# First attention of a four-layer graph network: mask conversions spread over the whole chunk, choice, spread, rows and counts placed anew

## The chip, the cores and the metric

The program runs on the 8 cores of one Trainium2 chip. In the stage that is changed every core does the whole work by itself. The metric is the device time in microseconds (us) of the slowest core, as the median of several runs.

## What is computed

Four layers follow one another. The first is a graph attention over 4096 nodes with 128 features:

```python
h = inlayer2 @ W.T + b
f1 = h @ w1 + b1
f2 = h @ w2 + b2
logits = f1[:, None] + f2[None, :]
bias_mat = NEG_BIG * (1.0 - (adj_mat > 0).astype(jnp.float32))
coefs = jax.nn.softmax(jax.nn.leaky_relu(logits, 0.01) + bias_mat, axis=-1)
vals = coefs @ inlayer
...
x = x + _L0_gnn_ref(_layernorm(x, axis=-1), ..., adj, ...)
```

A mixture of experts, a second graph attention and a self-attention with a feed-forward part follow; the change doesn't touch them.

## The kernel before, in words

`stage_gat` does the first attention with keys on the partitions. The 4096 queries are cut into 8 chunks c of 512 columns (`CW`), the 4096 keys into 32 tiles j of 128 rows (`NT`). A unit is one key tile of one chunk, 128x512 values, so there are 256 units (`U`), numbered u = 32c + j. One unit passes through four engines:

- logit (VectorE, L408) writes the unit into one of 8 slots of `gat_logits` (`LS`); it waits until the exponential of the unit 8 earlier has read the slot.
- mask adds 0 or a large negative number from the bf16 mask `gat_nm`. GpSimd does it (L370), but VectorE does it for every unit with u % 16 = 15 (L416, `on_dve`).
- exp (ScalarE, L468) writes one of 6 slots of `gat_probs` (`PSL`); it waits for the values of the unit 6 earlier.
- values (TensorE, L511) multiplies it with the node features into `gat_po`.

The masks come from the int32 adjacency in memory. SyncE issues a read of 512 KB for each two key tiles (L558) into one of four slots; one VectorE instruction of 128x1024, the **conversion** (`to_mask`, L565), turns it into bf16. A chunk has 16. Two mask buffers alternate by chunk, so chunk c+1's masks are converted while chunk c is attended.

A softmax needs a bound on each query's largest logit. It comes from **counts** (TensorE, L479: masks times a bucket code, 16 steps a chunk, 8 matmuls each, into the single buffer `gat_pc`), then the **choice** (VectorE, L390 to L399: a chain of small operations), the **spread** (TensorE, L492: 8 + 8 matmuls that lay two vectors along rows, into `gat_pr` and `gat_pl`), the **rows** (ScalarE, L460: a copy of one of them to SBUF), **alone** (TensorE, L500, a third vector) and **alone_out** (VectorE, L423, its copy). The first logit of a chunk waits for the rows. **finish** (TensorE L519, then VectorE L428 and L432) closes a chunk, **stats** (L96) prepares the next layer norm.

Each engine works its instructions in order. The order is written out by `chunk_plan`: each step has a position in units, chunk c's are shifted by 32c, the list is sorted by position (ties in the order of appending), and each engine takes its own steps from it. Logit j stands at j - 4, exp j at j, values j at j + 4. Positions are no times: an engine goes on as soon as its semaphores allow. The conversions of chunk 0 are made in the stage ahead.

Of the kernel before, what the change touches and what calls it, by code (L numbers as in the profile page):

```python
# [24 lines left out]
NT = N // P  # L25
# [275 lines left out]
def stage_gat(k, g, adjT):  # L301
# [3 lines left out]
    PJ = GAT_PAIR  # L305
    QN = NT // PJ
# [3 lines left out]
    LEAD = 4  # L310
    U = NC * NT
    STATS = 8
    with ExitStack() as ctx:
        NM = g.masks
        L = k.sb(ctx, "gat_logits", [P, LS, CW], F32)
# [12 lines left out]
        converted, counted, chosen, spread = g.converted, k.sem("gat_counted"), k.sem("gat_chosen"), k.sem("gat_spread")  # L328
        rows_in, alone_in, steps, rsteps = k.sem("gat_rows_in"), k.sem("gat_alone_in"), k.sem("gat_steps"), k.sem("gat_rsteps")
        logits, masked_pool, masked_dve = k.sem("gat_logits_done"), k.sem("gat_masked_pool"), k.sem("gat_masked_dve")  # L330
        probs, used, out_done, out_moved = k.sem("gat_probs_done"), k.sem("gat_probs_used"), k.sem("gat_out"), k.sem("gat_out_moved")

        def on_dve(u):

            return u % DVE_MASKS == DVE_MASKS - 1

        def dve_masks(u):

            return u // DVE_MASKS

        def chunk_plan(c):

            plan = []
            for j in range(NT):
                plan += [(j - LEAD, "logit", c, j), (j - LEAD + 3.0, "mask", c, j), (j, "exp", c, j), (j + LAG, "values", c, j)]
            plan += [(NT - 1 + LAG + 0.3, "finish", c, 0)]
            plan += [(NT - 1 + LAG + STATS, "stats", c, 0)]
            step = (NT - 8.0) / QN
            for q in range(QN):
                plan += [(-NT + q * step, "convert", c, q), (-NT + (q + 1.2) * step, "count", c, q)]  # L350
            plan += [(-7.0, "choose", c, 0), (-6.8, "spread", c, 0), (-5.6, "rows", c, 0), (-4.6, "alone", c, 0), (-3.4, "alone_out", c, 0)]
            return [(at_ + c * NT, *rest) for at_, *rest in plan]

        plan = sorted((p for c in range(NC) for p in chunk_plan(c)), key=lambda p: p[0])
        plan = [p[1:] for p in plan]

        with nc.Block() as block:
            @block.sync
            def _(sp):
                for n in range(QN, NC * QN):  # L360
                    g.read_adj(sp, adjT, n)
# [10 lines left out]
            @block.vector  # L372
            def _(dve):
                def convert(c, q):

                    if c == 0:
                        return
                    if c >= 2:
                        dve.wait_ge(masked_pool, (c - 1) * NT - dve_masks((c - 1) * NT))
                    g.to_mask(dve, c * QN + q)  # L380

                def choose(c):

                    ch = Chain(dve, steps, c, 6)
                    f1 = g.fcol[:, 0, c * CT:(c + 1) * CT]
                    count, F, z, M = (m4[:, i] for i in range(4))
                    dve.wait_ge(counted, (c + 1) * QN)
                    if c >= 1:
                        dve.wait_ge(spread, 2 * c)
                    ch.link(dve.tensor_tensor(above[:], pc[:], g.none[:].unsqueeze(1).broadcast_to([P, CT, BUCKETS]), ALU.is_gt))  # L390
                    ch.link(dve.tensor_reduce(count, above[:], AX.X, ALU.add))
                    ch.link(dve.tensor_scalar(F, count, g.grid[:, 0:1], g.grid[:, 1:2], ALU.mult, ALU.add))
                    ch.link(dve.tensor_tensor(z, F, f1, ALU.add))
                    ch.link(dve.scalar_tensor_tensor(out=M, in0=z, scalar=SLOPE, in1=z, op0=ALU.mult, op1=ALU.max))
                    dve.tensor_scalar(ecol[:], count, 0.5, None, ALU.is_lt).then_inc(chosen, 1)
                    dve.tensor_tensor(z, f1, M, ALU.subtract).then_inc(chosen, 1)
                    dve.scalar_tensor_tensor(out=F, in0=f1, scalar=SLOPE, in1=M, op0=ALU.mult, op1=ALU.subtract).then_inc(chosen, 1)
                    dve.wait_ge(chosen, 3 * c + 1)
                    dve.tensor_copy(k.lone[:, c * CT:(c + 1) * CT], ecol[:]).then_inc(steps, 1)  # L399

                def logit(c, j):

                    u = c * NT + j
                    if j == 0:
                        dve.wait_ge(rows_in, c + 1)
                    if u >= LS:
                        dve.wait_ge(probs, u + 1 - LS)
                    dve.scalar_tensor_tensor(out=L[:, u % LS], in0=pr[:, c % 2], scalar=g.f2s[:, 1, j:j + 1], in1=R[:, c % 2],  # L408
                                             op0=ALU.add, op1=ALU.max).then_inc(logits, 1)

                def mask(c, j):

                    u = c * NT + j
                    if on_dve(u):
                        dve.wait_ge(logits, u + 1)
                        dve.tensor_tensor(L[:, u % LS], L[:, u % LS], NM[:, c % 2, j], ALU.add).then_inc(masked_dve, 1)  # L416

                def alone_out(c):

                    dve.wait_ge(spread, 2 * c + 2)  # L420
                    if c >= 2:
                        dve.wait_ge(out_done, c - 1)
                    dve.tensor_copy(erow[:, c % 2], pl[0:1]).then_inc(alone_in, 1)  # L423

                def finish(c):

                    dve.wait_ge(out_done, c + 1)
                    dve.reciprocal(rd[:], po[:, c % 2, :, D]).then_inc(rsteps, 1)  # L428
                    dve.wait_ge(rsteps, c + 1)
                    for t in range(CT):  # L430
                        xt = k.X[:, c * CT + t]
                        dve.scalar_tensor_tensor(out=xt, in0=po[:, c % 2, t, 0:D], scalar=rd[:, t:t + 1], in1=xt,  # L432
                                                 op0=ALU.mult, op1=ALU.add).then_inc(out_moved, 1)

                for what, c, i in plan:
                    if what == "logit":
                        logit(c, i)
                    elif what == "mask":
                        mask(c, i)
                    elif what == "convert":  # L440
                        convert(c, i)
                    elif what == "choose":
                        choose(c)
                    elif what == "alone_out":
                        alone_out(c)
                    elif what == "finish":
                        finish(c)
                    elif what == "stats":
                        dve.wait_ge(out_moved, (c + 1) * CT)
                        k.tile_stats(dve, range(c * CT, (c + 1) * CT))  # L450
# [118 lines left out]
class Graph:  # L569
# [3 lines left out]
    QN = 4 * CT  # L573
# [36 lines left out]
def build(nc, a, out):  # L610

    with ExitStack() as top:
        k = Core(nc, top)
        k.lone = k.sb(top, "lone", [P, NT], BF16)
        stage_constants(k, a["x"])
        with ExitStack() as ctx:
            g = Gat(k, ctx)
            stage_gat_vectors(k, g, a)
            stage_gat(k, g, a["adjT"])
        with ExitStack() as mid:  # L620
            gm = Graph(k, mid)
            with ExitStack() as ctx:
                gm.stage_first(k, ctx)
                Y = k.sb(ctx, "moe_Y", [P, NT, D], F32)
                YT = k.sb(ctx, "moe_YT", [P, N], F32)
                stage_moe(k, gm, a, Y, YT)
            stage_graph_attention(k, gm, a)
        with ExitStack() as ctx:
            SX = k.sb(ctx, "sa_SX", [P, OT_N, D], F32)
            MIX = k.sb(ctx, "sa_MIX", [P, OT_N, D], F32)  # L630
            stage_self_attention(k, a, SX, MIX)
            stage_feed_forward(k, a, SX, MIX)
        stored = k.sem("stored")
        with nc.Block() as block:
            @block.sync
            def _(sp):
                sp.dma_start(out.rearrange("(t p) f -> p t f", p=P), k.X[:, 0::CORES]).then_inc(stored, 16)
                sp.wait_ge(stored, 16)
# [1504 lines left out]
```

## Time and profile before

| what | us |
|---|---|
| median of 3 runs | 1909.02 (1907.84 to 1941.88) |
| the profiled execution | 1914.3 |
| span of its slowest core, core 6 | 1912.1 |
| spans of the others | 1891.3 (core 3) to 1906.5 |
| busy on core 6 over the span: PE / DVE / ACT / POOL | 1648.3 / 1462.5 / 1059.3 / 1054.1 |

The profile's engines: PE is TensorE's matmuls, PEld its weight loads, DVE VectorE, ACT ScalarE, POOL GpSimd, SP SyncE. All rows are of core 6 unless a group says otherwise. `stage_gat` takes about the stretch from 64.7 to 473 us of the span. An instruction's start in a timeline is when it was taken up; a duration includes the time it was held up inside.

### The profile page before, as it was taken

The page shows a single profiled execution, that of the slowest core. Times are in us where ns is not written, and L with a number is a line of the kernel's source. Part 1 is how long each engine was busy: PE and PEld are TensorE (multiplying, and loading weights), DVE is VectorE, ACT ScalarE, POOL GpSimd, SP SyncE. Part 2 cuts the span into 40 slices and gives each one's busy share as a digit, 9 for nine tenths or more (in the row PEclk, how much of TensorE's full clock was granted, in tenths as well). Part 3 has the DMA queues.
Part 4 walks back from the last instruction along what each step waited for, and adds up shares of the span by engine and source line. Part 5 has one row for each costly group of instructions (what it writes and reads, how often), then busy time and mean ns, then how long its engine had stood idle before and what let it go on. Part 6 is the DMA issues. An engine that isn't in the chain of part 4 may idle for free. (4 is left out here: it accounts for less than half of the span.)

```text
span 1912.1 us, 36644 instructions; the slowest of 8 cores (1891.3 to 1912.1 us)
## 1 busy us (share of the span) xinstructions
PE 1648.3 (86%) x13628; PEld 1043.2 (55%) x13628; DVE 1462.5 (76%) x2772; ACT 1059.3 (55%) x1903; POOL 1054.1 (55%) x877
## 2 busy tenths in 40 slices
PE   3688888888997998899999999999997799999982
PEld 3678878788644443444444444444444356666661
DVE  5698888886677977877888877878624588888865
ACT  0244444445485765567767766667785534444441
POOL 0487777787342066645555545555553456666660
PEclk9898888889798999999999999999998889999995
DMA  6455555540131013232323222323100400000000
GB/s 223 156 168 161 166 160 162 176 133 14 54 96 54 12 45 100 80 98 78 100 79 98 80 89 78 100 74 102 37 1 26 111 1 1 1 1 1 1 1 10
DMA packets 49958, 149.66 MB, mean 78 GB/s; under 512 B 10197, under 2 KB 14357, under 8 KB 49654
## 3 DMA queue, kind: packets, MB, share of 16 engines
q1 hardware_dynamic: 49206, 145.75, 25.3%
q8 instruction: 109, 1.79, 0.4%
q0 software_dynamic: 576, 1.57, 0.3%
q14 instruction: 67, 0.55, 0.1%
HBM read 141.86 MB, written 0.26 MB: 74 GB/s over the span
## 5 line engine op out<-in xcount | busy, mean ns | idle before, releaser
L1094 POOL TENSOR_TENSOR ga_probs_lo<-ga_probs,ga_probs_hi 128x512 f16<-128x512 f32 x363 | 439.1, 1224 | 398.4 <-ACT ga_probs_hi L1255 397.2
L1252 ACT ACTIVATE ga_probs<-ga_pt 128x512 f32<-128x512 f32 x512 | 306.7, 599 | 231.7 <-PE ga_pt L1348 228.9
L370 POOL TENSOR_TENSOR gat_logits<-gat_logits,gat_nm 128x512 f32<-128x512 f32 x240 | 323.1, 1380 | 113.6 <-DVE gat_logits L408 113.6
L1113 DVE CUSTOM_DVE_ANT_0 ga_junk<-ga_pm,ga_nm 128x1024 bf16<-128x1024 f32 x256 | 311.4, 1216 | 43.7 <-PE ga_pm L1300 39.3
L1255 ACT ACTIVATE ga_probs_hi<-ga_pt 128x512 f16<-128x512 f32 x512 | 306.3, 598 | 0.9 <-PE ga_poB L1374 0.9
L1650 POOL TENSOR_TENSOR sa_probs_lo<-sa_probs 128x1024 f16<-128x1024 f32 (+2 forms) x192 | 216.8, 1142 | 126.2 <-ACT sa_probs L1776 125.7
L511 PE MATMUL gat_po<-gat_V,gat_probs 128*128 128x129 f32 x2048 | 280.0, 293 | 0.4 <-ACT gat_probs L468 0.4
L468 ACT ACTIVATE gat_probs<-gat_logits,gat_f2s 128x512 f32<-128x512 f32 x256 | 182.6, 721 | 158.1 <-PE gat_po L511 80.3
L511 PEld LDWEIGHTS gat_po<-gat_V,gat_probs 128*128 128x128 f32 x2048 | 258.8, 205 | 3.0 <-ACT gat_probs L468 2.2
L1776 ACT ACTIVATE sa_probs<-sa_pt 128x1024 f32<-128x1024 f32 (+15 forms) x256 | 159.6, 624 | 178.5 <-PE sa_pt L1721 177.0
L1348 PEld LDWEIGHTS ga_pt<-identb,ga_nm 128*128 128x128 bf16 x2048 | 158.7, 98 | 123.5 <-issue 1.9
L1343 PE MATMUL ga_pt<-ga_qA,ga_kA 128*128 128x512 f16 x512 | 195.6, 382 | 15.3 <-ACT ga_probs_hi L1255 14.0
L408 DVE SCALAR_TENSOR_TENSOR gat_logits<-gat_pr,gat_f2s,gat_rows 128x512 f32<-128x512 f32 x256 | 180.6, 737 | 27.0 <-ACT gat_rows L460 25.1
L1348 PE MATMUL ga_pt<-identb,ga_nm 128*128 128x128 bf16 x2048 | 198.8, 219 | 0.0
L1358 PE MATMUL ga_poA<-ga_probs_hi,ga_V 128*128 128x512 f16 x512 | 195.4, 382 | 0.7 <-ACT ga_probs_hi L1255 0.5
L1345 PE MATMUL ga_pt<-ga_qB,ga_kB 66*128 66x512 f16 x512 | 195.7, 382 | 0.0
L1173 DVE TENSOR_TENSOR ga_probs_lo<-ga_probs,ga_probs_hi 128x512 f16<-128x512 f32 x149 | 117.3, 788 | 71.6 <-ACT ga_probs_hi L1255 70.5
L607 DVE TENSOR_SCALAR ga_nm<-ga_adj 128x1024 bf16<-128x1024 int32 x128 | 120.9, 950 | 55.4 <-DMA ga_adj<-in_adj 45.6
L1371 PE MATMUL ga_poB<-ga_probs_lo,ga_V 128*32 128x512 f16 x1024 | 140.2, 388 | 6.5 <-DVE ga_probs_lo L1173 4.5
L565 DVE TENSOR_SCALAR gat_nm<-gat_adj 128x1024 bf16<-128x1024 int32 x128 | 135.3, 1060 | 11.9 <-DMA gat_adj<-in_adjT 11.9
L1373 PE MATMUL ga_poB<-ga_probs_lo,ga_V 128*1 128x512 f16 x512 | 137.6, 383 | 0.0
L1374 PE MATMUL ga_poB<-ga_probs_hi,ga_V 128*1 128x512 f16 x512 | 137.6, 383 | 0.0
(347 smaller groups left out, 2938.4 us busy)
## 6 DMA issues: line engine op xcount, KB each, us to landing
gat_adj<-in_adjT SPq DMA_DIRECT2D x128, 512.0 KB, 5.0
ga_adj<-in_adj SPq DMA_DIRECT2D x128, 512.0 KB, 3.8
in2T<-in_inlayer2T SPq DMA_DIRECT2D x1, 2048.0 KB, 9.3
sa_KS<-sa_khi SPq DMA_DIRECT2D x16, 128.0 KB
sa_QS<-sa_qhi POOLq DMA_DIRECT2D x8, 128.0 KB, 3.9
sa_KS<-sa_klo SPq DMA_DIRECT2D x8, 128.0 KB
sa_causA<-in_causal_rows SPq DMA_DIRECT2D x1, 512.0 KB
sa_QS<-sa_qlo POOLq DMA_DIRECT2D x4, 128.0 KB, 4.1
```

What stands on the lines that cost most here:

```text
L370: pool.tensor_tensor(L[:, u % LS], L[:, u % LS], NM[:, c % 2, j], ALU.add).then_inc(masked_pool, 1)
L468: nc.scalar.activation(Pr[:, u % PSL], L[:, u % LS], ACT.Exp, bias=g.f2s[:, 0, j:j + 1]).then_inc(probs, 1)
L511: mm = nc.tensor.matmul(po[:, c % 2, t, 0:D + 1], Pr[:, u % PSL, t * P:(t + 1) * P], g.V[:, j, :], start=(j == 0 and t % 2 == 0), stop=Fal ...
L1094: pool.tensor_tensor(Pl[:, n % HSL], Pr[:, n % PSL], Ph[:, n % HSL], ALU.subtract).then_inc(lows_pool, 1)
L1113: dve.tensor_tensor_reduce(junk[:], pm[:, i % 2], NM[c % 2][:, q // 4, keys], 1.0, -2 * BIG, ALU.add, ALU.max, mx[:, c % 2, h, q // 4, q % ...
L1252: nc.scalar.activation(Pr[:, n % PSL], pt[:, n % 2], ACT.Exp).then_inc(probs, 1)
L1255: nc.scalar.activation(Ph[:, n % HSL], pt[:, n % 2], ACT.Exp).then_inc(highs, 1)
L1343: nc.tensor.matmul(pt[:, n % 2], kA[:, h, j * P:(j + 1) * P], qA[:, h, queries], start=True, stop=False, skip_group_check=True)
L1345: nc.tensor.matmul(pt[:, n % 2], kB[:, h, j * P:(j + 1) * P], qB[:, h, queries], start=False, stop=False, skip_group_check=True)
L1348: mm = nc.tensor.matmul(pt[:, n % 2, t * P:(t + 1) * P], NM[c % 2][:, t, j * P:(j + 1) * P], k.identb[:], start=False, stop=(t == CT - 1), ...
L1358: nc.tensor.matmul(poA[:], V[:, j, h, 0:2 * DH], Ph[:, n % HSL], start=(j == 0), stop=(j == NT - 1), skip_group_check=True)
L1650: eng.tensor_tensor(Pl[:, u % PSL, :, o:OWN], Pr[:, u % PSL, :, o:OWN], high(u, o), ALU.subtract).then_inc(done, 1)
```

## The change

Conversions stand one per two units over the whole chunk instead of one per 1.5 units over its first 24; each waits on GpSimd's masks only for the key tiles that it overwrites, no longer for the whole chunk that had the buffer before. A count stands 5.5 units behind its conversion instead of 1.8. The choice moves from -7.0 to -9.5, the spread from -6.8 to -3.6, the rows from -5.6 to -3.9, alone from -4.6 to 0.2, alone_out from -3.4 to -2.2 (all relative to the chunk's start).

```diff
--- before.py
+++ after.py
@@ -310,6 +310,7 @@
     LEAD = 4
     U = NC * NT
     STATS = 8
+    AHEAD = 5
     with ExitStack() as ctx:
         NM = g.masks
         L = k.sb(ctx, "gat_logits", [P, LS, CW], F32)
@@ -345,10 +346,9 @@
                 plan += [(j - LEAD, "logit", c, j), (j - LEAD + 3.0, "mask", c, j), (j, "exp", c, j), (j + LAG, "values", c, j)]
             plan += [(NT - 1 + LAG + 0.3, "finish", c, 0)]
             plan += [(NT - 1 + LAG + STATS, "stats", c, 0)]
-            step = (NT - 8.0) / QN
             for q in range(QN):
-                plan += [(-NT + q * step, "convert", c, q), (-NT + (q + 1.2) * step, "count", c, q)]
-            plan += [(-7.0, "choose", c, 0), (-6.8, "spread", c, 0), (-5.6, "rows", c, 0), (-4.6, "alone", c, 0), (-3.4, "alone_out", c, 0)]
+                plan += [(q * PJ - 42.5, "convert", c, q), (q * PJ - 42.5 + AHEAD + 0.5, "count", c, q)]
+            plan += [(-9.5, "choose", c, 0), (-3.6, "spread", c, 0), (-3.9, "rows", c, 0), (0.2, "alone", c, 0), (-2.2, "alone_out", c, 0)]
             return [(at_ + c * NT, *rest) for at_, *rest in plan]
 
         plan = sorted((p for c in range(NC) for p in chunk_plan(c)), key=lambda p: p[0])
@@ -376,7 +376,8 @@
                     if c == 0:
                         return
                     if c >= 2:
-                        dve.wait_ge(masked_pool, (c - 1) * NT - dve_masks((c - 1) * NT))
+                        last = (c - 2) * NT + (q + 1) * PJ
+                        dve.wait_ge(masked_pool, last - dve_masks(last))
                     g.to_mask(dve, c * QN + q)
 
                 def choose(c):
```

## Rows read from the trace of the kernel before

**Rows 1.** Timeline, ScalarE: the rows' copy of chunks 2 and 7 (start, duration, line)
```profile
171.48 0.60 ACT L460 ACTIVATE gat_rows<-gat_pl 128x512 f32<-128x512 f32 x1 [7.01 <-PE gat_pl L492]
...
426.99 0.60 ACT L460 ACTIVATE gat_rows<-gat_pl 128x512 f32<-128x512 f32 x1 [7.01 <-PE gat_pl L492]
```

**Rows 2.** Windows of one chunk: us, busy of PE, PEld, DVE, ACT, POOL, PEclk, DMA, GB/s
```profile
223.06:274.16 51.10, 43.37 (x418) 41.31 (x418) 45.29 (x70) 23.33 (x34) 41.24 (x30) 0.90 0.53 165
270.97:274.16 3.19, 3.19 (x17) 3.19 (x17) 0.08 (x2) 0.63 (x2) 0.65 (x1) 0.50 0.00 0
```

**Rows 3.** Waits in 130:420: who <- for whom: us in total, times, longest
```profile
POOL gat_logits L370 <- DVE gat_logits L408: 51.8, 27, 3.4
...
PE gat_pc L479 <- DVE gat_nm L565: 27.8, 24, 2.1
...
DVE gat_logits L408 <- ACT gat_rows L460: 15.6, 5, 3.1
...
DVE gat_erow L423 <- PE gat_pl L500: 12.6, 5, 2.6
```

**Rows 4.** Timeline, VectorE, from the last conversions to the next chunk's start
```profile
264.65 2.05 DVE L408 SCALAR_TENSOR_TENSOR gat_logits<-gat_pr,gat_f2s,gat_rows 128x512 f32<-128x512 f32 x3
...
269.50 0.15 DVE L397 SCALAR_TENSOR_TENSOR gat_m<-gat_fcol,gat_m 128x4 f32<-128x4 f32 x1
...
274.16 0.75 DVE L408 SCALAR_TENSOR_TENSOR gat_logits<-gat_pr,gat_f2s,gat_rows 128x512 f32<-128x512 f32 x1 [3.11 <-ACT gat_rows L460]
...
277.44 0.68 DVE L423 COPY gat_erow<-gat_pl 1x512 f32<-1x512 f32 x1 [2.54 <-PE gat_pl L500]
```

**Rows 5.** Timeline, POOL and DVE: conversions against masks
```profile
243.11 1.16 POOL L370 TENSOR_TENSOR gat_logits<-gat_logits,gat_nm 128x512 f32<-128x512 f32 x1
243.38 1.44 DVE L565 TENSOR_SCALAR gat_nm<-gat_adj 128x1024 bf16<-128x1024 int32 x1
244.23 1.60 POOL L370 TENSOR_TENSOR gat_logits<-gat_logits,gat_nm 128x512 f32<-128x512 f32 x1
245.40 0.98 DVE L565 TENSOR_SCALAR gat_nm<-gat_adj 128x1024 bf16<-128x1024 int32 x1
245.80 1.60 POOL L370 TENSOR_TENSOR gat_logits<-gat_logits,gat_nm 128x512 f32<-128x512 f32 x1
...
248.40 0.68 DVE L565 TENSOR_SCALAR gat_nm<-gat_adj 128x1024 bf16<-128x1024 int32 x1
```

**Rows 6.** Groups by line in 130:420, the conversions: count, busy us, mean ns
```profile
L565 DVE TENSOR_SCALAR gat_nm<-gat_adj 128x1024 bf16<-128x1024 int32 x95 | 105.1, 1106 | 0.0
```

**Rows 7.** Timeline, VectorE: its own mask, the conversion after it, and a finish
```profile
250.57 1.64 DVE L416 TENSOR_TENSOR gat_logits<-gat_logits,gat_nm 128x512 f32<-128x512 f32 x1
...
253.45 1.20 DVE L565 TENSOR_SCALAR gat_nm<-gat_adj 128x1024 bf16<-128x1024 int32 x1
...
286.46 1.13 DVE L432 SCALAR_TENSOR_TENSOR X<-gat_po,gat_rd,X 128x128 f32<-128x128 f32 x4
```

**Rows 8.** Timeline, TensorE, around the chunk's start
```profile
269.71 2.08 PE L492 MATMUL gat_pr<-ident,gat_m 128*128 128x128 f32 x8 [3.01 <-DVE gat_m L397]
271.58 1.92 PE L492 MATMUL gat_pl<-ident,gat_m 128*128 128x128 f32 x8
...
276.37 1.03 PE L500 MATMUL gat_pl<-ident,gat_ecol 128*1 128x128 f32 x8
277.34 5.63 PE L511 MATMUL gat_po<-gat_V,gat_probs 128*128 128x129 f32 x48
282.80 0.40 PE L479 MATMUL gat_pc<-gat_code,gat_nm 128*128 128x64 bf16 x8
```

**Rows 9.** The same spread on core 3, one chunk earlier
```profile
219.25 1.16 PE L492 MATMUL gat_pr<-ident,gat_m 128*128 128x128 f32 x8 [2.99 <-DVE gat_m L397]
```

**Rows 10.** Timeline, the stage's start: reads, the first choice
```profile
64.71 1.75 SPq L558 DMA_DIRECT2D gat_adj<-in_adjT  x4
...
68.69 0.42 DVE L390 TENSOR_TENSOR gat_above<-gat_pc,gat_none 128x256 f32<-128x256 f32 x1 [4.25 <-PE gat_pc L479]
...
70.48 0.15 DVE L397 SCALAR_TENSOR_TENSOR gat_m<-gat_fcol,gat_m 128x4 f32<-128x4 f32 x1
```

## Prediction, made before the changed kernel was run

> **What bounds the kernel now.** Start with the period of the stage. The copies of the rows mark the chunks: chunk 2's starts at 171.48, chunk 7's at 426.99, so a chunk takes 255.51 / 5 = 51.10 us [rows 1]. Next, who is idle in it. In one chunk VectorE is busy 45.29 us, GpSimd 41.24, ScalarE 23.33 [rows 2]. TensorE shows 43.37, but that is stretched by waits and by its clock: at full clock the values of six units take 5.63 us, 0.94 each, and a count step adds some 0.24 (its 0.40 overlaps what follows), so 32 units and 16 counts are 34 us, and spread, alone and finish add about 6 [rows 8]. Then the waits of five chunks: VectorE stands 15.6 us for the rows and 12.6 us for alone, 3.1 + 2.5 = 5.6 a chunk; with 45.3 busy that is the period. GpSimd's 51.8 us are waits for VectorE's logits [rows 3]. TensorE's 27.8 us for conversions look like the prize of the longer count lag, but nobody stands behind TensorE there: VectorE is 8 slots ahead. **VectorE bounds the stage**; I give the count waits no gain.
>
> The timeline shows how the 5.6 us arise. VectorE makes the choice (until 269.65), does the two logits it has left, stands 3.11 us for spread and rows, does one logit, stands 2.54 us for alone [rows 4]. TensorE stood 3.01 us for the choice, then took 3.8 us for the spread [rows 8].
>
> **What VectorE's 45.3 us contain.** A logit takes 0.66 us back to back (three in 2.05) [rows 4]. A conversion takes 0.68 when GpSimd is quiet, and up to 1.44. Read these rows as a hand-over: the mask from 243.11 ended when the next was taken up at 244.23, the conversion asked for at 243.38 ended at 244.82, 0.59 later; the next mask, taken up at 244.23, lasted 1.60 instead of 1.16; and the conversion asked at 245.40 again ended 0.58 after the mask's end at 245.80 [rows 5]. So the two never run together: a conversion waits for the running mask's end and the next mask waits for the conversion. A mask costs 1.12 us of this turn-taking, a mask that had to let a conversion go first 1.57 (244.23 to 245.80). With two logits between conversions the request comes 0.59 + 1.32 = 1.91 us after the last grant, and the second mask ends at 1.57 + 1.12 = 2.69: 0.78 us are lost. With one logit between them the request comes at 1.25 and the grant at 1.57: 0.32 lost.
>
> The Trainium skill states the same in "SBUF — State Buffer", section "SBUF: two separate sides": the port pair of VectorE and GpSimd is an exclusive lock held for the whole instruction, not a split of bandwidth. It speaks against this change; what a mere split would make of it is the second rival.
>
> **Part 1, the even conversions.** Before, conversions stand every 1.5 units, one and two logits alternating: 1.57 + 2.69 = 4.26 us for three units, 1.42 a unit over 24 units. After, two logits always lie between: 2.69 for two units, 1.345 a unit over all 32. VectorE needs only 1.91 of the 2.69; the pattern holds itself, because the next request always falls into the second mask. Conversions grow from 1106 ns on average [rows 6] towards 1.4 us: 16 x some 0.3 = 5 us a chunk of new waiting on the bounding engine. The sum is built from one conversion's grant to the next, 16 intervals a chunk:
> - ten plain ones (among them that with the stats: 0.8 us fits the 0.78 that is lost anyway): 26.9
> - the finish (1.25 us with its reciprocal [rows 7]): one more mask fits in, 3.81, and the next interval is 2.45, as GpSimd has run dry: 6.3
> - VectorE's own mask in the middle of the chunk: from its start at 250.57 to the next conversion's end 254.65 [rows 7]: 4.1
> - the choice, now between two logits of one pair. It takes 3.0 us beside GpSimd (end of the third logit 266.7, its last vector 269.65 [rows 4]), and 1.95 with GpSimd quiet (68.69 to 70.63 [rows 10]). After it starts GpSimd has 1.4 us of work left, so 2.5: 0.59 + 0.66 + 2.5 + 0.66 = 4.4
> - the interval ahead of alone_out, where one mask is VectorE's: 2.6
> - that with alone_out: 0.6 + wait + 0.6 + own mask 0.6 + two logits 1.3, and a mask of 0.5 to 1.1 still running: 3.6 + wait.
> Together 47.9 + wait.
>
> **Part 2, the boundary.** Time from the end of the choice. TensorE, which has been blocked at the first count of the following chunk (it needs the choice to free its buffer), does that count and one unit of values, then the spread. Core 6 ran the spread at the lower clock, 1.2 GHz (0.50 of full [rows 2], after 3 us of idleness), in 3.8 us; core 3's first half took 1.16 instead of 2.08 [rows 8, 9]. I take the slow one: about 0.4 + 1.5 + 3.8 = 5.7, rows at 6.35. VectorE has five logits and three conversions ahead of its first logit of the chunk and comes at 6.64: **the 3.1 us for the rows vanish**, with 0.3 to spare (2 at full clock). Next, alone: behind the spread TensorE has four units of values and two counts, 4 x 0.94 + 0.5, and alone 1.03: done at 11.1. VectorE asks at 9.2. So a wait of **1.9 us** stays (bounds: 0 at full clock throughout, 5.6 with all of it at the lower). Chunk: 47.9 + 1.9 = 49.8, against 51.1: 1.3 less.
>
> **Part 3, edits I cost at nothing.** The narrower wait of a conversion: before, it never showed, as conversions had no idle time in five chunks [rows 6]; after, its masks lie some 24 units back. The choice ahead of the last count in the list (-9.5 against -7.0): behind VectorE's wait would stand all logits. The values of the unit at that point were asked for as a logit 5 units (7 us) earlier, and mask, exp and values take under 5. Cover 2 us. The count 5.5 units behind: also in time. SyncE's reads: one per 2.69 us instead of 2.13 between conversions; no wait before, less load after.
>
> **Part 4, both ends.** Four of chunk 1's conversions now stand ahead of the first logit. Three fill the spread's time. The first stands ahead of the choice and needs a read issued at 64.71; the choice began at 68.69 [rows 10]. Cost 0 to 2, I take 0.5, and 0.3 for a count ahead of the spread: +0.8. At the end four conversions fewer are left, so that chunk 7's start has none as cover: 1.7 less up to its first logit, and one logit more is out before alone: 1.1 less. Chunk 0 stays as it is (its boundary had no waits of this kind): +0.2.
>
> **Sum.** Six full chunks x 1.3 = 7.8, + 2.8 - 0.8 - 0.2 = **9.6 us less**. The profiled execution took 1914.3, 5.3 above the median; 1914.3 - 9.6 - 5.3 = **1899 us**. No more than 2% can be told from no change here, so this is "within 2%": the stage is a fifth of the span, and 2% would be 38 us, 5.4 a chunk.
>
> **Rivals.**
> - Full clock at the boundary: the spread now starts after a shorter block and with values ahead of it. Spread 2 us, no wait for alone, chunk 48.4: 6 x 2.7 + 1.8 = 18 less, **1891**. Against it: TensorE is still blocked about 2.5 us by the choice, and that fell to the lower clock before.
> - Turn-taking doesn't bind: conversions keep their mean of 1106 ns [rows 6], as a split of bandwidth would have it, or because GpSimd runs dry often. Chunk: 45.3 + 1.9 - 0.5 for the shorter choice = 46.7: 6 x 4.4 + 1.8 = 28 less, **1881**. For it: GpSimd has 10 us of idleness a chunk. Against it: nothing in the interval of two logits lets it run dry.
> - Slower: **the wait for alone grows.** It stands behind values of unit -4, 3.4 units later than alone_out in the list, and before alone stood ahead of it by 1.2. If TensorE stays at 1.2 GHz until alone, values double and the wait is 5.6: chunk 53.5, 6 x 2.4 - 1.8 = 13 more, **1922**. It decides from a wait above 3.5 us. For it: the lower clock is seen in each boundary of core 6. Against it: 3 us after the spread the rows of six units run at full speed.
> - The change does nothing to the time: what the even conversions lose (5 us) equals what the rows give: 1909.
>
> **How the numbers follow.** Forecast 0.42, full clock 0.13, no turn-taking 0.13, slower alone 0.17, no change 0.10; 0.05 lies with something that runs TensorE at the lower clock through whole chunks (then it is the bound), over 2% slower. The range reaches from the second rival to the third: 1881 to 1922. Over 2% faster needs chunks of 45.7 us and is left 0.04, over 2% slower 0.06.
>
> **What the profile would show.** Conversions with a mean near 1.3 us and most at 1.44; the rows' copies 49.8 us apart; no wait of L408 for L460 but in chunks 0 and 7; L423 waiting about 2 us a chunk; no wait of L479 for L565; VectorE busy about 47 to 48 of a chunk. I am wrong if conversions stay near 1.1 us (then faster), or if L423 or L390 wait over 3 us a chunk (then slower).

## The result and the profile after

Four runs beside the kernel before on the same chip: 1893.23 us against 1910.76, ratio 0.9892 (95% interval 0.9859 to 0.9924), 20.6 us or 1.1% less. One execution of each kernel in which the cores of a die ran some per cent slower is in the medians, but left out of the ratio. The profiled execution took 1888.1, its slowest core, now core 2, 1886.0. That lies inside the range of 1881 to 1922 and on the forecast side, but the gain is twice the 9.6 us of the sum. Line numbers from L379 on have moved by one (L408 is L409, L565 is L566); L370 stays.

Where the time went, between the slowest cores of the two profiled executions. The copies of the rows, as in [rows 1], ScalarE, chunks 2, 4 and 7:

```profile
172.67 0.58 ACT L461 ACTIVATE gat_rows<-gat_pl 128x512 f32<-128x512 f32 x1
...
267.73 0.58 ACT L461 ACTIVATE gat_rows<-gat_pl 128x512 f32<-128x512 f32 x1
...
409.65 0.58 ACT L461 ACTIVATE gat_rows<-gat_pl 128x512 f32<-128x512 f32 x1
```

From chunk 2 to chunk 7 it is 236.98 us instead of 255.51: 18.5 less. A full chunk takes 47.55 instead of 51.10. From chunk 0's copy to chunk 2's it is 91.6 instead of 97.2 (5.6 less), behind chunk 7's copy 1.8 less, and the first copy comes 12.1 us after the stage's first count instead of 9.5 (2.6 more). Together 23.3 less. The remaining 2.9 of the 26.2 between these two executions lie outside the stage: different cores, a stage entered 4 us later, and later stages that vary from run to run. Core 6 was also the slowest case of the kernel before. On the mean of the eight cores the profiled executions are 20.2 us apart (1902.1 and 1881.9): 14.9 less from chunk 2 to chunk 7, 3.7 less ahead of it, 2.3 less behind it, 1.7 more up to the first copy. That the copies have no idle time noted says at once that ScalarE no longer waits 7 us for the spread.

How much of the 3.5 us a chunk is TensorE's clock can be read from the kernel before, on a core where the spread ran at full clock in two boundaries running (core 3, chunks 2 and 3; the spread is that of [rows 9]):

```profile
173.12 0.60 ACT L460 ACTIVATE gat_rows<-gat_pl 128x512 f32<-128x512 f32 x1 [5.28 <-PE gat_pl L492]
...
221.34 0.60 ACT L460 ACTIVATE gat_rows<-gat_pl 128x512 f32<-128x512 f32 x1 [5.28 <-PE gat_pl L492]
```

That chunk took 48.22 us, with waits of VectorE of 1.4 us for the rows and 1.4 for alone. So with the spread at full clock in both kernels the change is worth 0.7 us a chunk (48.22 to 47.54); the other 2.9 come because the spread leaves the lower level. Of the 40 spreads of chunks 2 to 6 on eight cores, 23 took over 3 us in the kernel before and 3 in the changed one (about 2 us is full clock).

One chunk by engine, the columns as in [rows 2]:

```profile
267.73:315.33 47.60, 43.29 (x421) 41.62 (x420) 47.05 (x70) 23.06 (x34) 39.52 (x31) 0.89 0.60 177
```

VectorE is busy 47.05 of 47.60: it bounds the stage as before, but without a hole. GpSimd dropped from 41.24 to 39.52, which fits that some conversions now find it dry and hold no mask up. The waits that [rows 3] showed, in the same stretch of the changed kernel:

```profile
POOL gat_logits L370 <- DVE gat_logits L409: 48.2, 36, 1.6
ACT gat_probs L469 <- DVE gat_logits L417: 48.1, 13, 3.8
...
PE gat_po L512 <- ACT gat_probs L469: 28.7, 25, 3.3
...
PE gat_pc L480 <- DVE gat_m L398: 3.3, 5, 1.8
...
DVE gat_logits L409 <- ACT gat_rows L461: 1.0, 1, 1.0
DVE gat_erow L424 <- PE gat_pl L501: 0.9, 1, 0.9
DVE gat_above L391 <- PE gat_pc L480: 0.8, 3, 0.3
```

The 15.6 and 12.6 us for rows and alone are gone; the two that are left belong to chunk 7, which has no conversions as cover. TensorE no longer waits for conversions at all. New is the last row: on this core the choice waits up to 0.3 us for its own counts.

The conversions, all of the stretch as in [rows 6], and VectorE around a choice:

```profile
L566 DVE TENSOR_SCALAR gat_nm<-gat_adj 128x1024 bf16<-128x1024 int32 x92 | 116.5, 1267 | 0.0
```

```profile
255.27 1.40 DVE L409 SCALAR_TENSOR_TENSOR gat_logits<-gat_pr,gat_f2s,gat_rows 128x512 f32<-128x512 f32 x2
256.58 1.44 DVE L566 TENSOR_SCALAR gat_nm<-gat_adj 128x1024 bf16<-128x1024 int32 x1
257.95 1.40 DVE L409 SCALAR_TENSOR_TENSOR gat_logits<-gat_pr,gat_f2s,gat_rows 128x512 f32<-128x512 f32 x2
259.27 1.44 DVE L566 TENSOR_SCALAR gat_nm<-gat_adj 128x1024 bf16<-128x1024 int32 x1
260.63 0.74 DVE L409 SCALAR_TENSOR_TENSOR gat_logits<-gat_pr,gat_f2s,gat_rows 128x512 f32<-128x512 f32 x1
261.61 0.42 DVE L391 TENSOR_TENSOR gat_above<-gat_pc,gat_none 128x256 f32<-128x256 f32 x1 [0.24 <-PE gat_pc L480]
...
264.25 0.68 DVE L566 TENSOR_SCALAR gat_nm<-gat_adj 128x1024 bf16<-128x1024 int32 x1
...
271.54 1.20 DVE L566 TENSOR_SCALAR gat_nm<-gat_adj 128x1024 bf16<-128x1024 int32 x1
272.67 0.67 DVE L424 COPY gat_erow<-gat_pl 1x512 f32<-1x512 f32 x1
```

Two logits, a conversion of 1.44, 2.69 us from one conversion to the next (256.58 to 259.27): the turn-taking. The conversion at 264.25 found GpSimd dry and took 0.68. The copy at 272.67 has no wait where it had 2.54 [rows 4].

### The profile page after: what moved, and what is told of

Same layout as the page of the kernel before. It is cut to its first block and busy times, and to the rows that moved or that the text cites. A ratio compares the mean times of both kernels' runs of the same rounds, so it can differ in the third digit from the quotient of the medians.

```text
span 1886.0 us, 36644 instructions; the slowest of 8 cores (1875.4 to 1886.0 us)
## 1 busy us (share of the span) xinstructions
PE 1635.6 (87%) x13628; PEld 1030.9 (55%) x13628; DVE 1478.0 (78%) x2772; ACT 1057.5 (56%) x1903; POOL 1044.4 (55%) x877
## 5 line engine op out<-in xcount | busy, mean ns | idle before, releaser
L370 POOL TENSOR_TENSOR gat_logits<-gat_logits,gat_nm 128x512 f32<-128x512 f32 x240 | 313.0, 1338 | 102.7 <-DVE gat_logits L409 102.7
L512 PE MATMUL gat_po<-gat_V,gat_probs 128*128 128x129 f32 x2048 | 287.3, 293 | 36.7 <-ACT gat_probs L469 36.7
L1651 POOL TENSOR_TENSOR sa_probs_lo<-sa_probs 128x1024 f16<-128x1024 f32 (+2 forms) x192 | 216.8, 1142 | 126.0 <-ACT sa_probs L1777 125.5
L512 PEld LDWEIGHTS gat_po<-gat_V,gat_probs 128*128 128x128 f32 x2048 | 257.5, 202 | 48.6 <-ACT gat_probs L469 44.8
L409 DVE SCALAR_TENSOR_TENSOR gat_logits<-gat_pr,gat_f2s,gat_rows 128x512 f32<-128x512 f32 x256 | 178.8, 738 | 3.2 <-ACT gat_rows L461 2.0
L1174 DVE TENSOR_TENSOR ga_probs_lo<-ga_probs,ga_probs_hi 128x512 f16<-128x512 f32 x149 | 122.1, 820 | 67.4 <-ACT ga_probs_hi L1256 66.2
L566 DVE TENSOR_SCALAR gat_nm<-gat_adj 128x1024 bf16<-128x1024 int32 x128 | 147.4, 1154 | 20.8 <-DMA gat_adj<-in_adjT 20.8
L1794 DVE TENSOR_REDUCE sa_mx<-sa_pm 128x1 f32<-128x512 f32 x192 | 127.5, 687 | 10.8 <-PE sa_pm L1705 7.6
L1705 PE MATMUL sa_pm<-sa_KS,sa_QS 96*128 96x512 f16 x320 | 126.2, 397 | 10.7 <-PEq L1491 7.5
```

What stands on the lines that cost most here:

```text
L370: pool.tensor_tensor(L[:, u % LS], L[:, u % LS], NM[:, c % 2, j], ALU.add).then_inc(masked_pool, 1)
L512: mm = nc.tensor.matmul(po[:, c % 2, t, 0:D + 1], Pr[:, u % PSL, t * P:(t + 1) * P], g.V[:, j, :], start=(j == 0 and t % 2 == 0), stop=Fal ...
L1651: eng.tensor_tensor(Pl[:, u % PSL, :, o:OWN], Pr[:, u % PSL, :, o:OWN], high(u, o), ALU.subtract).then_inc(done, 1)
```

## The experiments

Each ran beside the kernel before on one chip; ratios are to it, with 95% intervals. "Chunk" is the distance between two copies of the rows on the slowest core, chunks 2 to 6.

### The even conversions alone

```diff
-            plan += [(-9.5, "choose", c, 0), (-3.6, "spread", c, 0), (-3.9, "rows", c, 0), (0.2, "alone", c, 0), (-2.2, "alone_out", c, 0)]
+            plan += [(-7.0, "choose", c, 0), (-6.8, "spread", c, 0), (-5.6, "rows", c, 0), (-4.6, "alone", c, 0), (-3.4, "alone_out", c, 0)]
```

(on top of the changed kernel)

> The even conversions, their counts 5.5 units behind and the narrower wait alone; choice, spread, rows, alone and alone_out stay at their old positions. Theory (turn-taking; the gain is at the boundary): sixteen intervals of 2.69 us cost as much as the old mixture, conversions grow to a mean of about 1.25 us, and TensorE is still blocked by the choice right ahead of the spread: chunks of 49.5 us (spread at full clock) to 52 us (at the lower one), median 1900 to 1917. Rival (the even conversions are what made the kernel faster, since VectorE no longer starves GpSimd): chunks near 47.6 and the whole gain, 1893.

Measured: 1925.65 us, ratio 1.0070 (1.0055 to 1.0085), chunks of 51.2 to 51.5. Even conversions with their later counts, and nothing else, cost 13 us. The chunks are as the theory had them, the time is 8 us beyond its range, and the rival, that the even conversions are what helps, is refuted. Little of the 13 us lies in full chunks: on the mean of the cores 2.9 us over five chunks, and 3.4 up to the first copy, 3.9 in the two chunks behind it, 3.1 behind the stage. VectorE around the chunk's start, where [rows 4] has the old one:

```profile
328.84 0.41 DVE L391 TENSOR_TENSOR gat_above<-gat_pc,gat_none 128x256 f32<-128x256 f32 x1
...
336.09 0.75 DVE L409 SCALAR_TENSOR_TENSOR gat_logits<-gat_pr,gat_f2s,gat_rows 128x512 f32<-128x512 f32 x1 [1.39 <-ACT gat_rows L461]
338.73 0.68 DVE L424 COPY gat_erow<-gat_pl 1x512 f32<-1x512 f32 x1 [1.89 <-PE gat_pl L501]
...
348.33 0.18 DVE L429 RECIPROCAL gat_rd<-gat_po 128x4 f32<-128x4 f32 x1 [1.91 <-PE gat_po L520]
```

Conversions behind the choice shorten the wait for the rows from 3.1 to 1.4 and that for alone to 1.9, but a new wait of 1.9 us appears at the finish, and TensorE stands 7.1 us ahead of the spread instead of 3.0. Behind that pause all 40 spreads of chunks 2 to 6 are slow:

```profile
331.64 2.07 PE L493 MATMUL gat_pr<-ident,gat_m 128*128 128x128 f32 x8 [7.09 <-DVE gat_m L398]
```

### The new positions alone

```diff
-            plan += [(-7.0, "choose", c, 0), (-6.8, "spread", c, 0), (-5.6, "rows", c, 0), (-4.6, "alone", c, 0), (-3.4, "alone_out", c, 0)]
+            plan += [(-9.5, "choose", c, 0), (-3.6, "spread", c, 0), (-3.9, "rows", c, 0), (0.2, "alone", c, 0), (-2.2, "alone_out", c, 0)]
```

(on top of the kernel before)

> The new positions of choice, spread, rows, alone and alone_out with the old conversions (one per 1.5 units over 24 units) and the old counts. Theory: five logits instead of two lie between the choice and the first logit of the chunk, but no conversions to fill the rest; waits of 1 to 2.5 us for the rows and of about 2.5 for alone remain, chunk 48 to 50, median 1895 to 1905. Rival (positions alone do it): chunk 47.6, 1893. Rival (choice ahead of the counts stalls VectorE): over 51, 1909 or more.

Measured: 1903.99 us, ratio 0.9948 (0.9932 to 0.9964), chunks of 48.7 to 49.8; as expected. In the stretch 130:420 VectorE waits 1.0 us a chunk for the rows, 2.3 for alone and 1.0 for the counts of the choice:

```profile
DVE gat_erow L423 <- PE gat_pl L500: 13.6, 6, 2.3
DVE gat_above L390 <- PE gat_pc L479: 6.2, 6, 1.0
DVE gat_logits L408 <- ACT gat_rows L460: 6.0, 6, 1.0
```

TensorE doesn't pause ahead of the spread, and none of the 40 spreads is slow:

```profile
264.40 1.06 PE L492 MATMUL gat_pr<-ident,gat_m 128*128 128x128 f32 x8
```

The chunks are still no shorter than the 48.2 of the kernel before at full clock. Read so, what the positions alone give is the clock.

So the two halves give -0.5% and +0.7%, and together -1.1%. They need each other: the conversions fill VectorE's time between choice and rows, and with the rows and alone placed late that filling meets a spread at full clock.

### Counts near their conversions

```diff
-    AHEAD = 5
+    AHEAD = 1
```

> The changed kernel with the counts 1.5 units behind their conversions instead of 5.5. If the count lag is worth nothing, as the prediction has it: chunks stay at 47.6, 1893. Rival: TensorE now meets the first count of the following chunk four units earlier and is blocked there by the choice for more than 3 us, with five units of values still ahead of the spread; the rows come 3 to 4 us late and the spread runs at the lower clock: chunks of 51 to 53, 1915 to 1930.

Measured: 1933.79 us, ratio 1.0108 (1.0091 to 1.0125), chunks of 52.2 to 54.9: the rival in time. TensorE is caught for 3.4 us, but the spread then runs at full clock (1.05), not at the lower one that the rival had. The count lag that the change brings is no idle edit; without it the change is a loss. Why, the next run took apart.

```diff
-                plan += [..., (q * PJ - 42.5 + AHEAD + 0.5, "count", c, q)]
+                plan += [..., (max(q * PJ - 41.0, -37.0), "count", c, q)]
```

> The changed kernel with the counts 1.5 units behind their conversions, but none ahead of -37: the first three counts of a chunk stay behind the previous choice, where the changed kernel has its first. This takes apart why near counts cost 2%. Theory now: TensorE was caught by the first count of the following chunk, which needs the choice; with that count where it was, the chunk is 47.6 to 49 us and the median 1893 to 1903. Rival: each near count waits for its conversion and so holds up the values: chunks stay at 52 to 54, 1930.

Measured: 1936.78 us, ratio 1.0152 (1.0119 to 1.0184), chunks of 53.6 to 54.65: again the rival. My theory, that the cost is TensorE being caught by the choice, fell: here it isn't caught and the time stays. TensorE's timeline behind a choice (which ended at 340.17) shows what catches it:

```profile
340.34 0.40 PE L480 MATMUL gat_pc<-gat_code,gat_nm 128*128 128x64 bf16 x8
341.57 0.41 PE L480 MATMUL gat_pc<-gat_code,gat_nm 128*128 128x64 bf16 x8 [0.83 <-DVE gat_nm L566]
344.25 0.61 PE L480 MATMUL gat_pc<-gat_code,gat_nm 128*128 128x64 bf16 x8 [2.27 <-DVE gat_nm L566]
344.67 2.07 PE L512 MATMUL gat_po<-gat_V,gat_probs 128*128 128x129 f32 x8
346.53 1.91 PE L493 MATMUL gat_pr<-ident,gat_m 128*128 128x128 f32 x8
```

The second and third count of the following chunk stand ahead of the spread in TensorE's order, and their conversions come out of VectorE only after the choice. The spread starts 6.4 us after the choice's end instead of 1.4, VectorE waits 3.9 us for the rows, 2.4 for alone and 2.5 at the finish. So the counts matter where they stand in front of the spread. This is read from the boundary; no run moved these two counts alone.

A point in between, all counts 3.5 units behind:

> The changed kernel with all counts 3.5 units behind their conversions instead of 5.5, so TensorE meets the first count of the following chunk two units earlier. Theory: it is blocked there some 2.7 us longer, the spread starts with more values ahead of it and at the lower clock; a chunk of 49 to 52 us, 1905 to 1920. Rival (only waits for conversions cost): a count 3.5 behind waits little, chunk under 48.5, under 1900.

Measured: 1913.4 us, ratio 0.9984 (0.9957 to 1.0011), chunks of 47.9 (core 0) to 49.6 (core 4, the slowest). (These lengths are of an execution of 1933 us; what it has beyond the median lies behind the stage.) In time as the theory had it, but the spread ran at full clock (1.06 for its first half), where the theory had the lower. TensorE's waits on core 4 are 21.5 us for conversions and 16.9 for the choice (3.4 at most), so this run can't tell the two causes apart.

The other side, 7.5 units behind:

> The changed kernel with the counts 7.5 units behind their conversions instead of 5.5: the last count stands two units further behind the choice that needs it. The changed kernel's choice waited 0.2 to 0.3 us for it in four of seven chunks, so the cover that the prediction put at 2 us is nearly gone. If so, two units more cost VectorE 2 to 2.7 us at each choice, chunk 49.5 to 50, median 1905 to 1912. Rival (the cover is there): chunk 47.6, 1893.

Measured: 1897.92 us, ratio 0.9902 (0.9876 to 0.9928), chunks of 48.35 in the main (one of 47.5, one of 49.6). Both expectations missed: the choice does wait for its counts now, mostly 1.1 us and once 2.4, but a chunk is only 0.8 longer, less than the wait; what takes up the difference was not followed. In the ratio it can't be told from the changed kernel.

And the kernel before with its counts alone moved back, so that the edit was tried without the rest:

```diff
-                plan += [(-NT + q * step, "convert", c, q), (-NT + (q + 1.2) * step, "count", c, q)]
+                plan += [(-NT + q * step, "convert", c, q), (min(-NT + q * step + 5.5, -7.4), "count", c, q)]
```

> The kernel before with its counts alone moved: 5.5 units behind their conversions instead of 1.8, the last three at -7.4 so that the choice at -7.0 still finds them. TensorE's waits for conversions (27.8 us in five chunks) nearly all go. The prediction gave them no worth, as nobody stands behind TensorE there: chunk stays 51.1, ratio 1.00 within 0.3%. Rival: held-up values weigh on the boundary, so chunks get 1 us or more shorter, ratio under 0.996.

Measured: 1913.92 us, ratio 1.0004 (0.9979 to 1.0029), chunks of 50.8 to 51.2. TensorE's waits for conversions fell from 27.8 to 18.6 us, less than expected, as the last counts still wait; ScalarE's waits for TensorE fell from 67.4 to 16.9. Neither moved the time, and TensorE still stood 2.4 to 3.2 us ahead of the spread. In the old order no count of the following chunk stands ahead of the spread.

### GpSimd takes VectorE's masks

```diff
-DVE_MASKS = 16
+DVE_MASKS = 256
```

> The changed kernel with GpSimd doing all masks but the last unit's, where VectorE did every 16th. Turn-taking: the interval with VectorE's own mask, 4.0 us, becomes a plain one of 2.69, and the one at the boundary about 1 us shorter: chunk 45.4, so about 16 us less than the changed kernel, 1877. Rival: GpSimd can't take them, as it becomes the bound (two masks more, 2.2 us a chunk): chunk 47.5 or more, 1893 or more.

Measured: 1881.45 us, ratio 0.9841 (0.9821 to 0.9860), chunks of 45.57 and 46.42 in turn. A gain of about 10 us on the changed kernel, two thirds of what was expected. The two lengths are the clock: the spread behind 303.80 runs slowly, the one behind 258.23 fast, though TensorE waited 2.5 us for the choice in both.

```profile
258.23 0.39 PE L480 MATMUL gat_pc<-gat_code,gat_nm 128*128 128x64 bf16 x8 [2.52 <-DVE gat_m L398]
259.43 1.05 PE L493 MATMUL gat_pr<-ident,gat_m 128*128 128x128 f32 x8
...
303.80 0.39 PE L480 MATMUL gat_pc<-gat_code,gat_nm 128*128 128x64 bf16 x8 [2.53 <-DVE gat_m L398]
305.23 1.92 PE L493 MATMUL gat_pr<-ident,gat_m 128*128 128x128 f32 x8
```

### Conversions on ScalarE

```diff
                 def convert(c, q):
 
-                    if c == 0:
-                        return
...
-                    g.to_mask(dve, c * QN + q)
+                    return
...
+                    if what == "convert":
...
+                        nc.scalar.activation(NM[:, c % 2, j * PJ:(j + 1) * PJ], g.adj[:, n % GAT_SLOTS], ACT.Identity,
+                                             bias=low[:], scale=BIG).then_inc(converted, 1)
```

(with `low` a column of -BIG, the same waits in front, and GpSimd's masks as in the run above. The comparison is left out, so this is right for adjacency entries of 0 and 1 alone.)

> GpSimd does all masks but the last, and the 112 conversions of chunks 1 to 7 run on ScalarE (scale and bias instead of a comparison: right for adjacency entries of 0 and 1 alone). If the turn-taking of conversions and masks is what makes a chunk 45 to 46 us once GpSimd does all masks, it is gone: GpSimd needs 32 x 1.14 = 36.5 us, VectorE about 30, and the bound is ScalarE with 23.3 + 16 x 1.1 = 41 or TensorE with 40; chunk 41 to 44, masks all near 1.15 us, median 1850 to 1870. Rival: the lock is not the matter but GpSimd's own pace or TensorE's clock: chunk stays at 45 to 46, 1880. Rival: ScalarE takes over 1.4 us for a conversion and becomes a worse bound: over 47, 1893 or more.

Measured: **1831.16 us, ratio 0.9578 (0.9560 to 0.9596)**, chunks of 38.7: below the expected 41 to 44, and the time below the expected 1850 to 1870. A conversion takes 1.04 us of ScalarE's time (the exponential behind the one at 203.97 starts at 205.01), and its duration stays within 1131 and 1138 ns, whatever GpSimd does; a mask on GpSimd is 1163 ns on average, where it was 1411 in the kernel before and 1336 in the changed one.

```profile
L373 POOL TENSOR_TENSOR gat_logits<-gat_logits,gat_nm 128x512 f32<-128x512 f32 x210 | 235.4, 1163 | 15.7 <-DVE gat_logits L407 15.7
...
L464 ACT ACTIVATE gat_nm<-gat_adj,gat_low 128x1024 bf16<-128x1024 int32 x87 | 98.6, 1133 | 0.0
```

```profile
234.12:272.80 38.68, 37.91 (x422) 36.88 (x418) 26.55 (x51) 37.05 (x50) 35.87 (x33) 1.00 0.70 218
```

TensorE, ScalarE and GpSimd are all within 3 us of the chunk's length, VectorE has 12 us to spare, and TensorE's granted clock is 1.00 throughout. This is the version that beats both kernels.

Its edit with the boundary's old positions:

> Conversions on ScalarE (adjacency entries of 0 and 1 alone), GpSimd with all masks but the last, but choice, spread, rows, alone and alone_out at the positions of the kernel before. Here VectorE is not the bound; the boundary costs GpSimd its idleness, 7.4 us a chunk in the kernel before. Theory: chunk 42 to 45 against 38.7, so 1855 to 1880. Rival (the placement only matters where VectorE bounds): chunk 38.7 to 40, 1831 to 1840.

Measured: 1871.62 us, ratio 0.9767 (0.9684 to 0.9850), chunks of 44.3 to 44.4. The placement is worth 5.6 us a chunk here, more than in the kernel that was changed, though VectorE no longer bounds: GpSimd waits 51.7 us for logits in 130:420, and VectorE, which makes them, waits 29.0 for the finish, 22.1 for the counts, 18.7 for the rows and 12.0 for alone. TensorE again stands 4.3 us ahead of the spread, which takes 3.8 us; with the new placement it takes 2.

### The first choice ahead of the first conversion

```diff
-            plan += [(-9.5, "choose", c, 0), ...]
+            plan += [(-9.5 if c else -11.0, "choose", c, 0), ...]
```

> The changed kernel with chunk 0's choice ahead of chunk 1's first conversion. The choice then doesn't wait for that conversion's read; from the stage's first count to the first choice about 3.95 us as in the kernel before, where the changed kernel has 5.8; the first logit 1 us earlier, as three conversions still wait for their reads ahead of it. The time is the changed kernel's within what one run can tell.

Measured: 1890.42 us in one run, and in the profile what the changed kernel has against it. First the changed kernel, then this one:

```profile
74.20 0.69 DVE L566 TENSOR_SCALAR gat_nm<-gat_adj 128x1024 bf16<-128x1024 int32 x1 [5.54 <-DMA gat_adj<-in_adjT]
74.81 0.42 DVE L391 TENSOR_TENSOR gat_above<-gat_pc,gat_none 128x256 f32<-128x256 f32 x1
```

```profile
71.75 0.42 DVE L391 TENSOR_TENSOR gat_above<-gat_pc,gat_none 128x256 f32<-128x256 f32 x1 [4.25 <-PE gat_pc L480]
...
79.53 0.69 DVE L566 TENSOR_SCALAR gat_nm<-gat_adj 128x1024 bf16<-128x1024 int32 x1 [0.56 <-DMA gat_adj<-in_adjT]
80.14 1.40 DVE L409 SCALAR_TENSOR_TENSOR gat_logits<-gat_pr,gat_f2s,gat_rows 128x512 f32<-128x512 f32 x2
```

The choice starts 4.5 us after VectorE's last step of the stage ahead (67.28) instead of 6.4 (68.44 in the changed kernel), but the logits still stand behind four reads: the wait moved from the first conversion to the later ones. On the mean of the cores the first copy comes 10.4 us after the first count instead of 10.8, not 1 us earlier.

## Why the prediction was right, and where it was not

**The turn-taking held, interval by interval.** Between the ends of conversions the changed kernel shows, for what the sum had as 2.69 / finish 3.81 and 2.45 / own mask 4.1 / choice 4.4 / ahead of alone_out 2.6 / with alone_out 3.6: 2.69 / 3.81 and 2.44 / 4.0 / 4.3 / 2.4 / 4.0. One more, that ahead of the own mask, is 2.44 where a plain 2.69 stood. The sum without a wait for alone was 47.9; the chunk is 47.55. The mean of the conversions came to 1267 ns where "near 1.3 us" stood. By the Trainium skill, "SBUF — State Buffer", section "SBUF: two separate sides", the lock on the port pair is exclusive and held for the whole instruction; the trace agrees (1.44 us for a conversion asked early in a mask, 0.68 with GpSimd dry), and with conversions moved to ScalarE masks are back at 1163 ns. The rival in which conversions keep 1106 ns is refuted.

**The wait for the rows went, as said.** VectorE does not stand there in the full chunks of core 2.

**The failed step: the wait of 1.9 us for alone, and with it the spread's clock.** It was 0. Part 2 let TensorE be blocked 2.5 us at the first count and run the spread at 1.2 GHz. On core 2 it was blocked 0.3 us and the spread took 1.06 + 1.06 us. The rival "full clock at the boundary" came true (1891 against the 1893 measured), and I had given it 0.13. What I missed stands in TensorE's rows ahead of a choice (the choice of the chunk at 261.61):

```profile
251.02 2.09 PE L512 MATMUL gat_po<-gat_V,gat_probs 128*128 128x129 f32 x8 [3.30 <-ACT gat_probs L469]
...
253.35 3.79 PE L512 MATMUL gat_po<-gat_V,gat_probs 128*128 128x129 f32 x16
...
263.75 0.39 PE L480 MATMUL gat_pc<-gat_code,gat_nm 128*128 128x64 bf16 x8 [0.31 <-DVE gat_m L398]
263.98 1.14 PE L512 MATMUL gat_po<-gat_V,gat_probs 128*128 128x129 f32 x8
264.95 1.06 PE L493 MATMUL gat_pr<-ident,gat_m 128*128 128x128 f32 x8
```

VectorE's own mask at 248.58 (unit 15 of the chunk), held up by the turn-taking, starves ScalarE for 3.8 us and TensorE for 3.3; then the clock is at its lower level, two units take 3.79 us instead of about 2, and TensorE is behind until the choice. It reaches the blocking count late, is blocked for less, and has the full clock for the spread. I had followed TensorE only from the choice on. Of 40 such boundaries (chunks 2 to 6, eight cores) 37 are of this kind; the block is 1.5 us in most, and 0.3 only where the slow stretch is longest, as here. The other three, one each on cores 1, 3 and 4, show the opposite. Core 1:

```profile
296.12 1.16 PE L512 MATMUL gat_po<-gat_V,gat_probs 128*128 128x129 f32 x8 [3.31 <-ACT gat_probs L469]
...
299.45 2.03 PE L512 MATMUL gat_po<-gat_V,gat_probs 128*128 128x129 f32 x16
...
308.85 0.59 PE L480 MATMUL gat_pc<-gat_code,gat_nm 128*128 128x64 bf16 x8 [2.73 <-DVE gat_m L398]
...
311.11 1.91 PE L493 MATMUL gat_pr<-ident,gat_m 128*128 128x128 f32 x8
```

The values behind this pause ran at full clock, TensorE caught up, was blocked 2.73 us, ran the spread at the lower clock, and VectorE waited 2.1 us for alone: there the prediction's step happened as written. The copy then comes 1.9 us late, so that this chunk takes 49.5 and the next 46.7; that 49.5 is near the sum's 49.8 is luck, as from choice to choice it is 48.6, 1.1 more than usual. Without the own mask (the run with GpSimd's masks) the block is the 2.5 us of the prediction in every chunk, and about half of the spreads are slow; a slow one costs 0.85 us a chunk there, not 1.9.

**The same oversight in part 3.** "Mask, exp and values take under 5 us, cover 2 us" was wrong: the values of unit -11, whose logit ended at 254.0, were through at about 261.4, 7.4 us later. On this core the cover is nil (waits of 0.1 to 0.3). On core 0, with a shorter slow stretch, the last count is done 0.9 us ahead of the choice, and on core 1, where TensorE kept its full clock, 2.6: the 2 us of the prediction need the full clock. With 7.5 units of lag a chunk is 0.8 us longer.

**Part 4 was mis-sized.** +0.8 was 2.6 between the two slowest cores and 1.7 on the mean of the cores: on core 2 the first conversion's read landed 5.3 us after its issue at 68.93, and it stood ahead of the choice. Against 20.6 us it is a small term.

**The term of each part.** Six chunks x 1.3 should have been some 3.5 each (18.5 us over five chunks, each 50.95 to 51.2 long on core 6 before). Of each 3.5, 2.9 come from the spread's clock, for which the sum had nothing. The sum was also worked out for core 6, the only one with a slow spread in each of these chunks; on the mean of the cores the gain is 3.0 a chunk. No worth for the counts' waits was right in the old order (ratio 1.0004), but "count lag at nothing" would have been wrong as a rule: in the new order it is worth over 2%.

What stays open: what decides whether the clock falls behind a given pause, as behind the 2.1 to 3.3 us ahead of the choice (37 of 40 times) and the 2.5 us of the run with GpSimd's masks (about every other time). And the narrower wait of a conversion was never tried by itself.

## What to carry to other kernels

Price a moved instruction by what the other engine is doing when it is asked for: where VectorE and GpSimd take turns, an even rhythm has its price (conversions of 1267 ns on average instead of 1106), and the same work on a third engine is free of it (4.2%, with the masks on GpSimd, against 1.1%). When one engine's step is moved past another's, list what is then in front of each handed-over result; with two more counts ahead of the spread, and all of them near, chunks grew by 7 us, while 27.8 us of waits for conversions in the kernel before cost no time. Compare chunks at the same clock before you put a gain down to the order: 2.9 of the 3.5 us here are TensorE's clock around the spread. And follow the starved engine back to its last pause, as its clock and its backlog at the critical point come from there.

## What the runs showed of the hardware that I had not expected

ScalarE converts 128x1024 int32 to bf16 with scale and bias in 1133 ns, and GpSimd's masks of 128x512 beside it take 1163 against 1142 at their fastest in the kernel before: no turn-taking between these two. VectorE's logit, which reads PSUM and one SBUF tile, keeps 0.66 us beside a running mask, while its mask, which reads two SBUF tiles, takes 0.67 to 1.64. And TensorE's granted clock over a chunk went from 0.90 to 1.00 when the stage became dense, without any change to a matmul.
